# A transformer tower on one core: one-hot class gather widened from 8 to 128 rows, own buffers at the turn of a round, new order of pieces

## The chip, the core and the metric

The kernel runs on one core of a Trainium2 chip. The metric is the device time of one execution in microseconds. TensorE is called PE, VectorE DVE, ScalarE ACT, GpSimd POOL and SyncE SP. All data is float32, and a float32 matmul is shown by the trace as several matmul instructions (two for the shapes spoken of here).

## The reference

64 images of 3 x 224 x 224 are cut into 64 patches each; a linear layer makes 128-wide tokens, a class token is put in front, and all are multiplied by a position table. Then:

```python
h = tok(x)                              # 64 images x 65 tokens x 128
h = h + attn(layernorm(h))              # 4 layers: 8-head softmax averaged over heads, decay bias,
                                        # causal mask, second softmax, three norms, FF of 512
h = h + ffn(layernorm(h))               # experts: 16 experts, each takes its 8 best tokens of an image,
                                        # gelu MLP, weighted by the gate, scattered back
```

In the last step the gate is a softmax over 16 logits per token; for each image every expert takes the 8 tokens with the highest affinity, and what the expert makes of them is added back to those tokens' rows.

## The kernel before, in words

**Tiling.** Eight images make a stream's batch, four streams (`STREAMS`) run interleaved, and two rounds (`ITERS`) cover the 64 images. A batch is 520 tokens: four tiles of 128 patch tokens, and a fifth slot whose first 8 rows are the class tokens. Everything stays in on-chip memory; only pixels come in and only results go out.

**Stages.** A round of a stream is: `patch0..5` and `embed` (pixels to tokens, in `starts`), `init`, `rs0`, `init2` (the first norm: DVE statistics at L955 and L960, ACT's reciprocal root at L758 and L760, DVE's normalising at L968, PE transposes at L1294, ACT's copy to `xT` at L740), then four layers (`projq` to `norm3`), then the experts: `moe1` (residual add L1172 and statistics), `moe2` (normalise into `nn`, transpose, copy), `gate` (logits, L1457), `moe3`, `moe4` (top 8 by DVE, one-hot matrices `OH` and `OHc`), `oh` and `ohc` (one-hots transposed by PE at L1484 and L1493, copied by ACT to `OHT` at L902 and to `OHcT` at L909), `xin0` and `xin2` (the gather), `moe6a/b` (first expert matmuls, L1541), gelu, `moe7a/b` (L1551), `moe8`, `moe9` (scatter and sum), `store`. The expert stages `moe6` to `moe7` take two streams together.

**The gather.** Tokens are picked by multiplying with one-hot matrices. One `xin` piece is one bank of 512 columns: a matmul of the class rows and then two of 128 rows for the patch tokens. A stream has two pieces, so there are 16 in all, that is eight gathers of a stream. The class part reads 8 rows, since `OHcT` is a tensor of 8 partitions:

```python
mm(ps[:, :], nn[h][0:IMG, TILES, :], OHcT[:, 2 * D * t:2 * D * (t + 2)], start=True, stop=False)   # L1526
for k in range(2):
    ins = mm(ps[:, 2 * D * k:2 * D * (k + 1)], nn[h][:, t + k, :],                                  # L1528
             OHT[:, 2 * D * (t + k):2 * D * (t + k + 1)], start=False, stop=(k == 1))
```

**Buffers shared before.** `zT` is `xT`: the gate's transposed tokens are written to the stream's `xT`, so the next round's `init` has to come after this round's `gate`. `st[h]`, `mv[h]` and `rs[h]` hold the statistics of every norm of a stream, the next round's first norm among them, so `init` comes after `moe2`, which still reads them. `sc[h]` holds the small per-row factors of the mixes and of the class attention.

**Order.** Every engine has a queue in program order. `plan()` writes these orders when the kernel is built: each piece has a cost and a list of what it follows (`STEPS`), and of the pieces that can start first, the one with the smallest due time goes next. The due time comes from the round, stream and layer (`ROUND`, `SKEW`, `LAYER`, `FEED`), the depth of what a piece follows, and one number for each engine and piece (`FIRST`). Nothing is reordered on the chip; a piece that waits holds its engine's queue.

Of the kernel before, what the change touches and what calls it, by code (L numbers as in the profile page):

```python
# [11 lines left out]
ACT = mybir.ActivationFunctionType  # L12
# [6 lines left out]
D = 128  # L19
# [8 lines left out]
STREAMS = 4  # L28
# [32 lines left out]
def shape_constants():  # L61
# [19 lines left out]
    for t in range(TILES):  # L81
# [27 lines left out]
STEPS = {  # L109
    "init": "dve 1.4 | dve.moe2- dve.embed; pe .7 | dve.init2 pe.gate-; act .8 | pe.init",  # L110
    "rs0": "act .5 | dve.init",
# [85 lines left out]
PAIRED = ("moe6a", "moe6b", "moe7a", "moe7b")  # L197
SKEW, LAYER, ROUND, FEED = 98.6, -759.3, 963.4, 2886.8
HANDOVER = 0.15
FIRST = {  # L200
# [8 lines left out]
    },  # L209
    "act": {  # L210
# [6 lines left out]
    },  # L217
    "dve": {
# [7 lines left out]
    },  # L226
    "pool": {
        "cls1": 1114, "clsx": -568, "ffn": 2159, "keys": 994, "norm3": -2016, "sum0": 263, "sum1": -1066,
        "sum2": -1001, "sum3": 3441,
    },  # L230
# [184 lines left out]
def vit_kernel(nc, x_main, x_rest, wp_main, wp_rest, cls0, pos, const, wqk, w1, w2, lvec, rows, gate, ew1, ew2, evec, out):  # L415
    ctx = ExitStack()
    with ctx:
        def sb(name, shape, dt=F32):
            return ctx.enter_context(nc.sbuf_tensor(name, shape, dt))

        def each(name, shape):
            return [sb(f"{name}{h}", shape) for h in range(STREAMS)]
# [33 lines left out]
        starts = [sb(f"h0n{i}", [D, SLOTN, D]) for i in range(STARTS)]  # L456
        xT = each("xT", [D, WIDE])
        xn = each("xn", [D, SLOTN, D + 1])
        qT = shared("qT", [D, TOK])
# [22 lines left out]
        nm = each("nm", [D, SLOTN])  # L482
        sc = each("sc", [D, 16])

# [13 lines left out]
        OHT = sb("OHT", [D, SLOTS * D])  # L498
        OHcT = sb("OHcT", [IMG, SLOTS * D])
        gG = sb("gG", [D, IMG])  # L500
# [111 lines left out]

        N_SET = 1 + 4 + 2 * STREAMS
        N_WP = 4
# [49 lines left out]
        def _(pool):  # L664
            pool.memset(pixr[:], 1.0).then_inc(set_pool.sem, 1)

            for z in (qx[0], EX[0], EcT[0], xc[0], *r1, *LC):
                pool.memset(z[:], 0.0).then_inc(set_pool.sem, 1)
# [64 lines left out]
        def _(act):  # L733
# [21 lines left out]
            def rstd(it, key, h):  # L755
                u = rs_order[key]
                act.wait_ge(ln_mv.sem, ln_mv.at(st_order[key], 0))
                act.activation(rs[h][:], mv[h][:, :, 1], ACT.Ln, bias=c_("eps")).then_inc(ln_ve.sem, 1)  # L758
                act.wait_ge(ln_ve.sem, ln_ve.at(u, 0))
                act.activation(rs[h][:], rs[h][:], ACT.Exp, scale=-0.5).then_inc(ln_rs.sem, 1)  # L760

# [17 lines left out]
            for seg, it, h, l in schedule("act"):  # L779
# [103 lines left out]
                elif seg == "moe2":  # L883
                    for j in range(2):
                        evacuate(it, seg, h, l, f"T{j}", zT[h][:, cols(j)])
                elif seg == "moe3":
# [17 lines left out]
                elif seg == "ohc":  # L904
                    for u in range(2):
                        J = job(it, seg, h, l, f"ohc{u}")
                        act.wait_ge(J.filled, J.nth)
                        ps = J.bank
                        act.copy(OHcT[:].rearrange("p (i e s) -> p s i e", i=IMG, s=SLOTS)[:, 4 * u:4 * u + 4],  # L909
                                 ps[0:IMG, :].rearrange("p (s i e) -> p s i e", s=4, i=IMG)).then_inc(J.drained, 1)  # L910
# [19 lines left out]
        @block.vector  # L930
        def _(dve):
            for h in range(STREAMS):
                dve.memset(xT[h][:, TOK:WIDE], 0.0)
                dve.memset(xn[h][:, :, D:D + 1], 1.0)
# [15 lines left out]
            def statistics(it, seg, h, l, source, ready):  # L950
                u = st_order[(it, ROOT[seg], h, l)]
                for j in range(2):
                    ready(j)
                    for s in nat(j):
                        ins = dve.bn_stats(st[h][:, s, :], source[:, s, 0:D])  # L955
                    ins.then_inc(ln_st.sem, 1)
                for j in range(2):
                    dve.wait_ge(ln_st.sem, ln_st.at(u, 0, j + 1))
                    for s in nat(j):
                        ins = dve.bn_aggr(mv[h][:, s, :], st[h][:, s, :])  # L960
                    ins.then_inc(ln_mv.sem, 1)

            def normalise(it, seg, h, l, taken, source, dst, halves=2):
                done = z_half if seg == "norm2" else n_half if seg == "norm3" else ln_in
                dve.wait_ge(ln_rs.sem, ln_rs.at(rs_order[(it, ROOT[taken], h, l)], 0))
                for j in range(halves):
                    for s in nat(j):
                        ins = dve.tensor_scalar(dst[:, s, 0:D], source[:, s, 0:D], mv[h][:, s, 0:1], rs[h][:, s:s + 1],  # L968
                                                ALU.subtract, ALU.mult)
                    ins.then_inc(done.sem, 1)  # L970
# [23 lines left out]
            for seg, it, h, l in schedule("dve"):  # L994
# [89 lines left out]
                elif seg in ("mix3", "mix4"):  # L1084
# [4 lines left out]
                    v = ps[:, 0:2 * (D + 1)].rearrange("p (t d) -> p t d", t=2)  # L1089
                    dve.reciprocal(sc[h][:, 8 + 2 * j:10 + 2 * j], v[:, :, D]).then_inc(r_rec.sem, 1)  # L1090
                    dve.wait_ge(r_rec.sem, r_rec.at(it, n, j + 1))
                    for i in range(2):
                        t = 2 * j + i
                        ins = dve.scalar_tensor_tensor(r1[h][:, t, :], v[:, i, 0:D], sc[h][:, 8 + t:9 + t],
                                                       xn[h][:, t, 0:D], ALU.mult, ALU.add)
# [167 lines left out]
        def _(pe):  # L1263
# [36 lines left out]
            for seg, it, h, l in schedule("pe"):  # L1300
# [147 lines left out]
                elif seg == "gate":  # L1448
# [7 lines left out]
                    for s in range(SLOTN):  # L1456
                        ins = mm(ps[:, EXPERTS * s:EXPERTS * (s + 1)], zT[h][:, D * s:D * (s + 1)], gw[:],  # L1457
                                 start=True, stop=True)
# [36 lines left out]
                elif seg == "ohg":  # L1495
# [19 lines left out]
                    for i in range(IMG):  # L1515
                        ins = pe.transpose(ps[:, IMG * i:IMG * (i + 1)], OHcT[:, D * i:D * (i + 1)],
                                           ident[0:IMG, 0:IMG])
                    ins.then_inc(J.filled, 1)
                elif seg in ("xin0", "xin2"):
# [5 lines left out]
                    ps = J.bank  # L1525
                    mm(ps[:, :], nn[h][0:IMG, TILES, :], OHcT[:, 2 * D * t:2 * D * (t + 2)], start=True, stop=False)  # L1526
                    for k in range(2):
# [97 lines left out]
```

## Time and profile before

| | |
|---|---|
| runs, median (range) | 1139.74 us (1135.14 to 1140.19), 3 runs |
| the profiled execution, its own time | 1137.36 us |
| its span, first to last instruction | 1135.4 us |
| mean granted TensorE clock | 0.935 |
| busy, PE / ACT / DVE / POOL | 84% / 75% / 73% / 38% |
| matmuls of PE | 6360 |

Busy shares are means over stages. The granted clock is the part of the full TensorE clock that the chip allowed; 1.00 is 2.4 GHz, 0.50 is 1.2 GHz. A slice with a value between them holds some of each.

### The profile page before, as it was taken

To read this page: it belongs to the slowest core of one execution; us is meant where nothing else is said; L and a number is where in the kernel's file an instruction comes from. 1 tells how busy PE (TensorE), PEld (TensorE's weight loads), DVE (VectorE), ACT (ScalarE), POOL (GpSimd) and SP (SyncE) were. 2 spreads that over 40 slices of the span, in tenths; PEclk is the share of its full clock that TensorE was granted. 3 is DMA by queue.
4 is the path that set the end of the run, shared out by engine and by line. 5 is a ranking of instruction groups with operands and counts; after the bars stand their busy time and mean duration, and the time that the engine had idled before them with its cause. 6 is when DMAs were issued, how large, how long until landed. Compare 5 with 4: busy or idle time off the path is not lost.

```text
span 1135.4 us, 21626 instructions
## 1 busy us (share of the span) xinstructions
PE 952.7 (84%) x6360; PEld 650.5 (57%) x6360; DVE 833.5 (73%) x3059; ACT 849.2 (75%) x3529; POOL 428.6 (38%) x433
## 2 busy tenths in 40 slices
PE   6999999988887788888987887787877887879967
PEld 2444665555555565566744665555555565656736
DVE  0358678688988888995566688688888988887422
ACT  0466778789999989756666776899899999866333
POOL 1123344346555544423122334555446555422000
PEclk9999999999999989999878898899999999979768
DMA  8776442510000000010000000000000000000000
GB/s 291 248 245 216 154 163 59 163 35 2 1 1 1 1 2 1 30 59 1 1 21 1 1 21 1 1 1 1 1 1 1 2 1 1 2 1 1 5 15 20
DMA packets 35307, 50.34 MB, mean 44 GB/s; under 512 B 2040, under 2 KB 33017, under 8 KB 34809
## 3 DMA queue, kind: packets, MB, share of 16 engines
q1 hardware_dynamic: 32312, 42.91, 12.1%
q10 hardware_dynamic: 2880, 6.06, 1.6%
q8 instruction: 54, 0.88, 0.3%
q14 instruction: 61, 0.49, 0.1%
HBM read 46.83 MB, written 2.13 MB: 43 GB/s over the span
## 4 chain that ended last, share of the span: by engine, by line
ACT 31%; PE 30%; DVE 30%; issue 4%; POOL 3%; DMA 1%; ACTq 0%; DVEq 0%; POOLq 0%
ACT P L825 15%; PE pp L1273 6%; DVE st L955 5%; PE ring L1441 4%; DVE nn L1131 4%; DVE A L991 3%; PE ring L1429 3%; ACT hT L876 3%; PE ring L1528 2%; POOL P L677 2%; PE S L1344 2%; ACT xT L742 2%; PE ring L1526 2%; PE ring L1541 2%; DVE mx L1019 2%
## 5 line engine op out<-in xcount | busy, mean ns | idle before, releaser
L825 ACT ACTIVATE P<-S,mx 128x65 f32<-128x65 f32 x1024 | 304.3, 322 | 39.5 <-DVE mx L1019 38.4
L677 POOL TENSOR_TENSOR P<-P,sm 128x520 f32<-128x520 f32 x128 | 135.6, 1060 | 329.5 <-DVE sm L984 328.8
L825 ACT ACTIVATION_READ_ACCUMULATOR P<-S,mx 128x1 f32 x1024 | 218.8, 214 | 0.0
L1429 PE MATMUL ring<-xT,w1s 128*128 128x264 f32 (+1 forms) x512 | 153.0, 422 | 31.8 <-ACT qT L742 20.1
L1441 PE MATMUL ring<-w2s,hT 128*128 128x128 f32 (+1 forms) x1280 | 161.5, 280 | 0.8 <-ACT hT L876 0.8
L991 DVE TENSOR_REDUCE A<-P 128x65 f32<-128x520 f32 x128 | 137.5, 1074 | 28.2 <-POOL P L677 27.3
L1441 PEld LDWEIGHTS ring<-w2s,hT 128*128 128x128 f32 (+1 forms) x1280 | 144.4, 175 | 21.4 <-issue 9.4
L1273 PE MATMUL pp<-pix,wpm 128*128 128x512 f32 x288 | 133.9, 606 | 12.3 <-DMA pix<-x_main 10.1
L1344 PE MATMUL S<-kX,qT 64*64 64x260 f32 x1024 | 88.5, 416 | 57.7 <-ACT P L825 49.1
L1429 PEld LDWEIGHTS ring<-xT,w1s 128*128 128x128 f32 x512 | 93.8, 202 | 68.2 <-ACT qT L742 26.0
L876 ACT ACTIVATE hT<-ring,vec 128x256 f32<-128x256 f32 (+1 forms) x256 | 110.4, 487 | 10.1 <-PE ring L1429 9.9
L1019 DVE TENSOR_REDUCE mx<-S 128x8 f32<-128x520 f32 x128 | 86.9, 679 | 18.5 <-PE S L1344 18.5
L1273 PEld LDWEIGHTS pp<-pix,wpm 128*128 128x128 f32 x288 | 53.5, 193 | 68.1 <-issue 64.6
L720 POOL TENSOR_TENSOR nn<-r,row 128x640 f32<-128x640 f32 x32 | 49.8, 1557 | 103.7 <-ACT r L748 103.7
L1327 PE MATMUL ring<-xT,wq 128*128 128x256 f32 (+1 forms) x256 | 68.1, 403 | 21.7 <-ACT xT L742 9.9
L1344 PEld LDWEIGHTS S<-kX,qT 64*64 64x64 f32 x1024 | 27.7, 134 | 93.1 <-ACT P L825 68.5
L955 DVE BATCH_NORM_STATS2 st<-r 128x6 f32<-128x128 f32 x360 | 75.0, 269 | 0.3
L758 ACT ACTIVATE rs<-mv,cst 128x5 f32<-128x5 f32 x112 | 35.5, 317 | 49.4 <-DVE mv L960 49.4
L1327 PEld LDWEIGHTS ring<-xT,wq 128*128 128x128 f32 x256 | 46.1, 194 | 41.0 <-ACT xT L742 19.2
L714 POOL TENSOR_TENSOR xc<-xn,cst 8x516 f32<-8x516 f32 x32 | 33.6, 1050 | 90.4 <-PE ring L1403 61.1
L726 POOL TENSOR_TENSOR xn<-nn,row 128x640 f32<-128x640 f32 x32 | 49.5, 1547 | 41.6 <-ACT nn L748 34.9
L742 ACT ACTIVATE xT<-ring,vec 128x256 f32<-128x256 f32 x112 | 58.4, 586 | 3.1 <-PE ring L1294 3.1
(167 smaller groups left out, 1945.6 us busy)
## 6 DMA issues: line engine op xcount, KB each, us to landing
pix<-x_main SPq DMA_DIRECT2D x48, 768.0 KB, 4.5
out<-nn SPq DMA_DIRECT2D x16, 128.0 KB
row<-rows ACTq DMA_DIRECT2D x4, 384.0 KB, 4.6
wpm<-wp_main SPq DMA_DIRECT2D x1, 1152.0 KB
w1s<-w ACTq DMA_DIRECT2D x4, 256.0 KB, 4.9
w2s<-w ACTq DMA_DIRECT2D x4, 256.0 KB, 5.6
ew1s<-ew ACTq DMA_DIRECT2D x1, 1024.0 KB, 5.7
ew2s<-ew ACTq DMA_DIRECT2D x1, 1024.0 KB, 7.0
```

The source lines that it names most:

```text
L677: pool.tensor_tensor(P[g][:], P[g][:], sm[g][:].unsqueeze(2).broadcast_to([D, HEADS, SEQ]), ALU.mult).then_inc(p_mul.sem, 1)
L742: i = act.activation(dst, src, ACT.Identity, bias=bias, scale=scale)
L825: i = act.activation(P[g][:, k, :], S[:, k // 4, SEQ * (k % 4):SEQ * (k % 4 + 1)], ACT.Exp, bias=mx[g][:, k:k + 1], accum_out=sm[g][:, k:k ...
L876: act.activation(hT[h][:, f, cols(j)], ps[:, 0:width(j)], ACT.Relu, bias=v_(l, f"b1_{f}")).then_inc(J.drained, 1)
L955: ins = dve.bn_stats(st[h][:, s, :], source[:, s, 0:D])
L991: dve.tensor_reduce(A8[h][:, t, :], P[g][:].rearrange("p h k -> p k h"), X, ALU.add).then_inc(a_in.sem, 1)
L1019: dve.tensor_reduce(m2, s4, X, ALU.max, negate=True).then_inc(s_max.sem, 1)
L1273: ins = mm(pp[:], wpm[:, PIECE * part + k, :], pix[i][:, :, k, :], start=(part + k == 0), stop=False)
L1327: mm(ps[:, 0:width(j)], wq[:, l, "qk".index(what), :], xT[h][:, cols(j)], start=True, stop=True).then_inc(J.filled, 1)
L1344: ins = mm(S[PATCHES * a:PATCHES * (a + 1), b, 0:HROWS * SEQ], qT[h][half, PATCHES * i:PATCHES * (i + 1)], kX[h][half, i].rearrange("p h k ...
L1429: mm(ps[:, 0:width(j)], w1s[:, l, D * f:D * (f + 1)], zT[h][:, cols(j)], start=True, stop=True).then_inc(J.filled, 1)
L1441: ins = mm(ps[0:rows_, D * i:D * (i + 1)], hT[h][:, f, D * s:D * s + rows_], w2s[:, l, f, :], start=(f == 0), stop=(f == FF // D - 1))
```

## The change

The class one-hot matrix `OHcT` gets 128 partitions, set to zero once at the start by POOL; ACT still writes its first 8 rows, the `ohg` transposes still read 8, and the gather's class matmul reads all 128, with all 128 rows of slot 4 of `nn` on the other side. The gate's tokens get one buffer `gT`, shared by the streams, so that `init` no longer follows the last round's `gate`, while PE's `moe2` follows the previous stream's `gate`. The first norm of a round gets own statistics `st0`, `mv0`, `rs0`, shared by the streams, so that `init` follows `moe1` instead of `moe2`, and `norm1` follows the last round's `moe2`. The reciprocals of `mix3` and `mix4` go to `nm[h]`, and `sc[h]` shrinks from 16 columns to 6. All numbers of the order table change.

```diff
-    "init": "dve 1.4 | dve.moe2- dve.embed; pe .7 | dve.init2 pe.gate-; act .8 | pe.init",
+    "init": "dve 1.4 | dve.moe1- dve.embed <dve.init2; pe .7 | dve.init2; act .8 | pe.init",
-    "norm1": "dve 1.35 | dve.mix4 dve.mixc",
+    "norm1": "dve 1.35 | dve.mix4 dve.mixc dve.moe2-",
-    "moe2": "dve 1.4 | act.rsm; pe .8 | dve.moe2; act .7 | pe.moe2",
+    "moe2": "dve 1.4 | act.rsm; pe .8 | dve.moe2 <pe.gate; act .7 | pe.moe2",
-SKEW, LAYER, ROUND, FEED = 98.6, -759.3, 963.4, 2886.8
+SKEW, LAYER, ROUND, FEED = -10.2, -616.0, 561.4, 3581.4
 FIRST = {
...
-        "moe2": 1280, "moe3": -2809, "moe4": -2901, "moe6a": 2544, "moe6b": -1496, "moe7a": 1162, "moe7b": 2277,
+        "moe2": 1183, "moe3": -2724, "moe4": -5199, "moe6a": 1764, "moe6b": 966, "moe7a": -12, "moe7b": 2567,
...
+        gT = sb("gT", [D, WIDE])
...
-        sc = each("sc", [D, 16])
+        sc = each("sc", [D, 6])
+        st0 = sb("stI", [D, SLOTN, 6])
+        mv0 = sb("mvI", [D, SLOTN, 2])
+        rs0 = sb("rsI", [D, SLOTN])
...
-        OHcT = sb("OHcT", [IMG, SLOTS * D])
+        OHcT = sb("OHcT", [D, SLOTS * D])
...
-            for z in (qx[0], EX[0], EcT[0], xc[0], *r1, *LC):
+            for z in (qx[0], EX[0], EcT[0], xc[0], OHcT, *r1, *LC):
                 pool.memset(z[:], 0.0).then_inc(set_pool.sem, 1)
...
-                        evacuate(it, seg, h, l, f"T{j}", zT[h][:, cols(j)])
+                        evacuate(it, seg, h, l, f"T{j}", gT[:, cols(j)])
...
+            dve.memset(gT[:, TOK:WIDE], 0.0)
...
-                    dve.reciprocal(sc[h][:, 8 + 2 * j:10 + 2 * j], v[:, :, D]).then_inc(r_rec.sem, 1)
+                    dve.reciprocal(nm[h][:, 2 * j:2 * j + 2], v[:, :, D]).then_inc(r_rec.sem, 1)
...
-                    mm(ps[:, :], nn[h][0:IMG, TILES, :], OHcT[:, 2 * D * t:2 * D * (t + 2)], start=True, stop=False)
+                    mm(ps[:, :], nn[h][:, TILES, :], OHcT[:, 2 * D * t:2 * D * (t + 2)], start=True, stop=False)
```

## Rows read from the trace of the kernel before

**Rows 1.** The page: busy time of PE, and its granted clock in 40 slices.
```profile
PE 952.7 (84%) x6360; PEld 650.5 (57%) x6360; DVE 833.5 (73%) x3059; ACT 849.2 (75%) x3529; POOL 428.6 (38%) x433
...
PEclk9999999999999989999878898899999999979768
```
**Rows 2.** Stretches: layers, turn of the round, tail. Columns: the line "core 0".
```profile
core 0: us, PE busy (x) PEld busy (x) DVE busy (x) ACT busy (x) POOL busy (x), PEclk, DMA share, GB/s
360.00:480.00 120.00, 98.13 (x711) 68.99 (x710) 105.43 (x408) 107.61 (x489) 59.47 (x58) 0.97 0.01 2
...
508.00:564.00 56.00, 52.45 (x354) 39.69 (x354) 32.03 (x125) 37.43 (x118) 10.98 (x11) 0.88 0.00 1
...
1060.00:1100.00 40.00, 29.34 (x225) 21.94 (x224) 15.22 (x41) 14.40 (x23) 0.00 (x0) 0.80 0.06 14
```
**Rows 3.** Timeline of PE, 586 to 598 us: start, length, what.
```profile
587.80 2.04 PE L1526 MATMUL ring<-OHcT,nn 8*128 8x512 f32 x2 [1.72 <-ACT OHcT L909]
589.77 2.08 PE L1528 MATMUL ring<-OHT,nn 128*128 128x256 f32 x4
```
**Rows 4.** Timeline of PE, 505 to 515 us.
```profile
506.98 1.09 PE L1526 MATMUL ring<-OHcT,nn 8*128 8x512 f32 x2 [0.21 <-ACT OHcT L909]
508.00 1.13 PE L1528 MATMUL ring<-OHT,nn 128*128 128x256 f32 x4
```
**Rows 5.** The six low spells of the clock that hold a gather.
```profile
536.00:551.00 15.00, 15.00 (x69) 11.13 (x68) 7.89 (x27) 7.49 (x37) 1.26 (x2) 0.54 0.00 1
587.00:598.00 11.00, 10.20 (x33) 4.68 (x34) 2.62 (x7) 6.24 (x25) 1.06 (x1) 0.54 0.01 1
615.00:629.00 14.00, 14.00 (x57) 8.39 (x59) 5.67 (x16) 8.03 (x39) 2.11 (x2) 0.51 0.01 2
...
1048.00:1063.00 15.00, 15.00 (x63) 11.36 (x62) 7.93 (x31) 4.20 (x10) 2.98 (x2) 0.54 0.00 0
1086.00:1104.00 18.00, 13.98 (x56) 8.05 (x55) 4.31 (x15) 5.07 (x7) 0.00 (x0) 0.53 0.00 0
1106.00:1117.00 11.00, 11.00 (x43) 7.26 (x42) 1.67 (x4) 3.60 (x4) 0.00 (x0) 0.53 0.01 1
```
**Rows 6.** A low spell without a gather, in slices of one microsecond.
```profile
396.00:397.00 1.00, 0.86 (x3) 0.80 (x4) 0.70 (x1) 0.97 (x4) 0.66 (x3) 0.82 0.00 0
397.00:398.00 1.00, 1.00 (x3) 0.70 (x3) 1.00 (x4) 0.88 (x4) 0.14 (x1) 0.50 0.00 0
398.00:399.00 1.00, 1.00 (x5) 0.89 (x4) 1.00 (x4) 0.60 (x2) 1.00 (x2) 0.50 0.07 16
399.00:400.00 1.00, 1.00 (x7) 1.00 (x6) 1.00 (x7) 1.00 (x3) 0.61 (x1) 0.50 0.00 0
400.00:401.00 1.00, 1.00 (x10) 0.97 (x9) 1.00 (x8) 0.91 (x3) 0.00 (x0) 0.98 0.00 0
```
**Rows 7.** Groups by form: busy and mean of one, then idle before.
```profile
L1528 PE MATMUL ring<-OHT,nn 128*128 128x256 f32 x64 | 28.6, 592 | 0.0
...
L1526 PE MATMUL ring<-OHcT,nn 8*128 8x512 f32 x32 | 25.5, 890 | 12.2 <-ACT OHcT L909 9.8 <-ACT xT L740 2.5
```
**Rows 8.** The chain that ended last: start, length, what.
```profile
587.80 2.04 PE ring L1526 x2
```
**Rows 9.** Timeline of DVE, 465 to 600 us.
```profile
488.73 1.36 DVE L968 TENSOR_SCALAR xn<-h0n,mv,rs 128x128 f32<-128x128 f32 x5
```
**Rows 10.** Timeline of PE, 465 to 560 us.
```profile
488.96 1.26 PE L1457 MATMUL ring<-gw,xT 128*128 128x16 f32 x10 [1.46 <-DVE h0n L1000]
...
523.46 0.60 PE L1294 MATMUL ring<-cst,xn 128*128 128x128 f32 x4
```
**Rows 11.** Timeline of POOL, 0 to 60 us.
```profile
2.53 2.34 POOL L668 MEMSET r<- 128x640 f32 x4
...
34.30 1.04 POOL L714 TENSOR_TENSOR xc<-xn,cst 8x516 f32<-8x516 f32 x1 [29.18 <-DVE xn L968]
```
**Rows 12.** Timeline of DVE, 0 to 60 us.
```profile
16.04 1.09 DVE L946 TENSOR_TENSOR h0n<-moe 8x128 f32<-8x128 f32 x5 [13.81 <-DMA wq<-wqk]
```

More of the change, by code:

```diff
@@ L201 @@
     "pe": {
[7 rows of a table removed]
[7 rows of a table added]
     },
     "act": {
[6 rows of a table removed]
[5 rows of a table added]
     },
     "dve": {
[7 rows of a table removed]
[7 rows of a table added]
     },
     "pool": {
-        "cls1": 1114, "clsx": -568, "ffn": 2159, "keys": 994, "norm3": -2016, "sum0": 263, "sum1": -1066,
-        "sum2": -1001, "sum3": 3441,
+        "cls1": 3201, "clsx": -1909, "ffn": 1259, "keys": 1946, "norm3": -4261, "sum0": 2542, "sum1": -1755,
+        "sum2": -120, "sum3": 5097,
     },
@@ L611, in width @@
             return CHUNK if j == 0 else TOK - CHUNK
-        N_SET = 1 + 4 + 2 * STREAMS
+        N_SET = 1 + 5 + 2 * STREAMS
         N_WP = 4
@@ L757, in rstd @@
                 act.wait_ge(ln_mv.sem, ln_mv.at(st_order[key], 0))
-                act.activation(rs[h][:], mv[h][:, :, 1], ACT.Ln, bias=c_("eps")).then_inc(ln_ve.sem, 1)
+                m, r = (mv0, rs0) if key[1] == "rs0" else (mv[h], rs[h])
+                act.activation(r[:], m[:, :, 1], ACT.Ln, bias=c_("eps")).then_inc(ln_ve.sem, 1)
                 act.wait_ge(ln_ve.sem, ln_ve.at(u, 0))
-                act.activation(rs[h][:], rs[h][:], ACT.Exp, scale=-0.5).then_inc(ln_rs.sem, 1)
+                act.activation(r[:], r[:], ACT.Exp, scale=-0.5).then_inc(ln_rs.sem, 1)
             act.wait_ge(pix_in[PIX - 1].sem, pix_in[PIX - 1].at(1, 0))
@@ L908, in _ @@
                         ps = J.bank
-                        act.copy(OHcT[:].rearrange("p (i e s) -> p s i e", i=IMG, s=SLOTS)[:, 4 * u:4 * u + 4],
+                        act.copy(OHcT[0:IMG, :].rearrange("p (i e s) -> p s i e", i=IMG, s=SLOTS)[:, 4 * u:4 * u + 4],
                                  ps[0:IMG, :].rearrange("p (s i e) -> p s i e", s=4, i=IMG)).then_inc(J.drained, 1)
@@ L951, in statistics @@
                 u = st_order[(it, ROOT[seg], h, l)]
+                s6, m = (st0, mv0) if seg == "init" else (st[h], mv[h])
                 for j in range(2):
@@ L954, in statistics @@
                     for s in nat(j):
-                        ins = dve.bn_stats(st[h][:, s, :], source[:, s, 0:D])
+                        ins = dve.bn_stats(s6[:, s, :], source[:, s, 0:D])
                     ins.then_inc(ln_st.sem, 1)
@@ L959, in statistics @@
                     for s in nat(j):
-                        ins = dve.bn_aggr(mv[h][:, s, :], st[h][:, s, :])
+                        ins = dve.bn_aggr(m[:, s, :], s6[:, s, :])
                     ins.then_inc(ln_mv.sem, 1)
@@ L965, in normalise @@
                 dve.wait_ge(ln_rs.sem, ln_rs.at(rs_order[(it, ROOT[taken], h, l)], 0))
+                m, r = (mv0, rs0) if seg == "init2" else (mv[h], rs[h])
                 for j in range(halves):
                     for s in nat(j):
-                        ins = dve.tensor_scalar(dst[:, s, 0:D], source[:, s, 0:D], mv[h][:, s, 0:1], rs[h][:, s:s + 1],
+                        ins = dve.tensor_scalar(dst[:, s, 0:D], source[:, s, 0:D], m[:, s, 0:1], r[:, s:s + 1],
                                                 ALU.subtract, ALU.mult)
@@ L1093, in _ @@
                         t = 2 * j + i
-                        ins = dve.scalar_tensor_tensor(r1[h][:, t, :], v[:, i, 0:D], sc[h][:, 8 + t:9 + t],
+                        ins = dve.scalar_tensor_tensor(r1[h][:, t, :], v[:, i, 0:D], nm[h][:, t:t + 1],
                                                        xn[h][:, t, 0:D], ALU.mult, ALU.add)
@@ L1456, in _ @@
                     for s in range(SLOTN):
-                        ins = mm(ps[:, EXPERTS * s:EXPERTS * (s + 1)], zT[h][:, D * s:D * (s + 1)], gw[:],
+                        ins = mm(ps[:, EXPERTS * s:EXPERTS * (s + 1)], gT[:, D * s:D * (s + 1)], gw[:],
                                  start=True, stop=True)
@@ L1515, in _ @@
                     for i in range(IMG):
-                        ins = pe.transpose(ps[:, IMG * i:IMG * (i + 1)], OHcT[:, D * i:D * (i + 1)],
+                        ins = pe.transpose(ps[:, IMG * i:IMG * (i + 1)], OHcT[0:IMG, D * i:D * (i + 1)],
                                            ident[0:IMG, 0:IMG])
```

37 rows, old and new, of the table FIRST are left out of this document.

## The prediction

> **What bounds the kernel now.** I read the page first. PE is the busiest engine, with 952.7 us of 1135.4, but ACT and DVE are close behind, and none is at its limit over the whole span [rows 1]. What stands out is the clock line: nines, with digits of 6 to 8 from the fifteenth slice on, thickest at the middle and at the end. The mean granted clock is 0.935, so half-clock time amounts to 2 x (1 - 0.935) x 1135.4 = about 148 us. Second, busy time by stretch [rows 2]. In the layers (360 to 480 us) ACT is busy 107.6 of 120 us and DVE 105.4, PE 98.1 at a clock of 0.97: ACT and DVE set the pace, with gaps. At the turn of the round (508 to 564 us) PE is busy 52.5 of 56 us at a clock of only 0.88, while ACT has 37.4 and DVE 32.0: PE is the bound, and a slow one. In the tail (1060 to 1100 us) POOL is idle and nothing else is left to fill in, at a clock of 0.80. Third, who is on the chain that ended last: in the low stretch from 587.8 us it goes through the 8-row class part of the gather, 2.04 us of PE [rows 8].
>
> Fourth, PE's own timeline. There are eight gathers, each of two pieces. In two of them the parts take 1.09 and 1.13 us [rows 4]; in the other six all parts, or all but the first, take 2.0 to 2.1 us [rows 3]. The reader is to see one computation at two prices. The means say the same: 890 ns for the class matmul and 592 ns for the patch matmuls, against 545 and 283 ns a piece at full clock [rows 4, 7].
>
> **Why the clock stays low.** A spell begins after PE has idled; before the row at 587.80 it idled 1.72 us waiting for ACT's copy of the class one-hots [rows 3]. What differs is the way back. In the spell from 396 us PE does 128-row work, is busy throughout, and the clock is back at full in the fifth slice; the low time, 2 x (1 - clock) summed, is 0.36 + 3 x 1.0 + 0.04 = 3.4 us [rows 6]. Of the 21 low spells that slices of 1 us show, ten are of this kind and length; five more hold idle time of PE. The six spells with a gather are different: PE is busy 15.00 of 15 us, 10.20 of 11, 14.00 of 14, 15.00 of 15 and 11.00 of 11, and still the clock is near 0.5 all along; the sixth has an idle part (13.98 of 18) [rows 5]. In them, half of the gather's time goes to matmuls whose operands have 8 rows; in the short spells PE did 128-row work. I take that as the difference: with the gather in 128 rows, its spells become short ones.
>
> A rule speaks against that. The Trainium skill (TensorE: Matmul & The Clock Gate, Part 1) explains the throttle by how busy the PE has been lately and lets sustained busy time release it. By that rule alone an 8-row matmul is busy like any other, widening it changes nothing, and this term would be 0 us instead of the 20 below; the trace shows busy PE and a half clock side by side for 14 us, so I side with the rows.
>
> **The change part by part.**
>
> *The gather with 128 rows.* The instruction count is the same (32 class matmuls of 512 columns), and at full clock the 8-row form costs what the columns cost: 1.09 us for two of 512, against 1.13 us for four 128-row ones of 256 [rows 4]. So no direct cost. The gain is the clock. If each spell with a gather shrinks to the 3.4 us of low time of the spell in rows 6, PE saves half of the rest. Low times from rows 5: 15 x 0.92 = 13.8, 11 x 0.92 = 10.1, 14 x 0.98 = 13.7, 15 x 0.92 = 13.8, and 11 x 0.94 = 10.3. Savings: 5.2, 3.4, 5.2 (the middle, 13.8 us together), 5.2 and 3.5. In the spell from 1086 us only the gather counts, since PE idles afterwards: at half clock its four parts take about 8.2 us, at full clock 4.4 [rows 3, 4], minus 1.7 for the first low stretch, so 2.1. Tail: 5.2 + 2.1 + 3.5 = 10.8 us.
>
> What of it lies on the path: in the tail all of it, since no other stream has work to put in [rows 2]. In the middle PE is busy 52.5 of 56 us and the chain goes through the gather [rows 2, 8], yet ACT and DVE follow closely behind with softmaxes that queue in their own order, so I take 0.7 of it, between 0.4 and 1: 9.7 us. Sum: 20.5 us.
>
> Bounds: if the spells from 536, 1048 and 1106 us don't begin at all (there the first class part still ran at full clock, and the fall came right behind it), another 3 x 1.7 = 5.1 us, and with the whole of the middle 4.1 more: 30. If the clock comes back after twice the low time of rows 6, 6 x 1.7 = 10.2 us less, and with 0.4 of the middle 10.2 + 4.1 less: 6.
>
> *The zeroing of `OHcT`.* One more POOL memset of 128 x 1024; four of 128 x 640 take 2.34 us, so about 1.0 us. POOL then has nothing until 34.3 us [rows 11]. Hidden; without that cover, 1 us. `gT` needs one memset of 120 columns on DVE, inside its 13.81 us of waiting for the first weights [rows 12]. Zero.
>
> *`gT` and the own statistics.* They remove two orders at the one turn of a round: `init` behind `gate` and behind `moe2`. Were these the limit? Stream 0's first norm of round two was done at 488.73 + 1.36 = 490.1 us, and its `gate` at 490.2 [rows 9, 10]; its transposes came only at 523.46 [rows 10]. So for 33 us neither buffer held it; PE's queue did, being full. The direct gain is 0. What is late next is PE itself, whatever comes first. The added order (PE's `moe2` behind the previous stream's `gate`) costs 0 too: stream 0's `gate` took 1.26 us at 488.96 [rows 10], and if it had to be awaited as a whole, that is all there is to wait. No waiting instruction is added; both sit in one queue in any case. In the first round none of this exists. `norm1` behind the last round's `moe2`: a layer later, nothing.
>
> *`nm` for `sc`.* Same instruction, same shape: 0.
>
> *The new order.* This is the part that no row prices. Every number of the table moves, so the queues of all engines differ, in the layers too. Bounds from both sides: at the turn ACT idles 56 - 37.4 = 18.6 us beside PE's slow stretch [rows 2]; a better mix of round one's end with round two's start could use most of that, say 15 us. The other way, the layers have ACT idle 12.4 of 120 us [rows 2]; an order that makes ACT wait a fourth more over the roughly 480 us of layer work with that picture costs 12.4 x 4 x 0.25 = 12 us, and one that is worse by half 25. Neither end is nearer; I take 0.
>
> **Sum.** 1137.4 - 20.5 = 1116.9, say 1117 us. The span is 1135.4 and 2.0 us lie around it, which stay. The profiled execution is 2.4 us below the median of the runs and inside their range.
>
> **The rivals.**
>
> *Rows count for nothing* (chance 0.13). The clock follows busy time, or idle time before it, whatever the rows are, as the page named above has it. Then the low spells stay, L1526 keeps its 890 ns, and what is left is the order: 1137 us, give or take 8. For it: every spell starts at an idle. Against it: the 14 us spells with a busy PE [rows 5] beside the short one [rows 6].
>
> *The turn gains as well* (0.15). Clock as forecast, and the new order lets round two's first layers run beside the experts of round one, taking 11 of the 15 us: 1106 us. For it: 33 us between a ready norm and its transposes [rows 9, 10], and ACT and DVE a third and more idle at the turn [rows 2]. Against it: PE was full, so only the time that the clock gives back can be filled.
>
> *The order costs more than the clock gives* (0.12). Place: the ACT queue in the layers, where softmax exponentials, the reciprocal roots and feed-forward drains share one order, with 107.6 of 120 us busy [rows 2]. A root or drain put behind a softmax piece that waits for its scores delays its stream. There are 32 passes (4 layers, 4 streams, 2 rounds); the point of decision is 20.5 / 32 = 0.64 us a pass. At 1.0 us a pass it is 32 - 20.5 = 11.5 us slower: 1149 us. For it: the whole table is new. Against it: four streams cover each other's delays, and a delay shows in the end only if all wait.
>
> *The forecast* (0.60): 1117 us, own range 1100 to 1131.
>
> **How the numbers follow.** A measurement of this kernel tells 0.5%, about 6 us, from no change. Forecast and second rival are wholly faster: 0.75. The first rival splits into 0.04 faster, 0.06 same and 0.03 slower; the third into 0.03 same and 0.09 slower. Faster 0.79, same 0.09, slower 0.12. The range takes in the forecast's bounds, the second rival down to 1095 us, and at the top the first rival's middle, 1138 us; the third rival and the outer half of the first are left out, under 2 in 10.
>
> **What would show it.** Right: L1526 with 128 rows at a mean near 600 to 700 ns instead of 890, L1528 below 420 instead of 592; spells with a gather no longer than 5 or 6 slices of 1 us; mean clock about 0.955 to 0.965; PE's busy sum down by 20 to 30 us; the tail from the last layer's end about 10 us shorter. Wrong: spells of 11 to 15 us with a busy PE again (first rival); ACT busy less than 107 of 120 us in the layers (third); or a fall of the time with the clock unchanged, which would make the order the cause and not the rows.

## The result and the profile after

The changed kernel takes 1085.96 us (median of 4 runs, 1084.05 to 1089.45) against 1139.74 us (4 runs too): a ratio of 0.955, 95% interval 0.952 to 0.959, so 4.5% faster. The forecast was 1117 us, its range 1095 to 1138: the gain is 54 us, where 20.5 had been worked out from the profiled execution.

The page of the changed kernel, busy time and clock:

```profile
PE 912.1 (84%) x6360; PEld 627.3 (58%) x6360; DVE 826.1 (76%) x3060; ACT 845.4 (78%) x3529; POOL 429.5 (40%) x434
...
PEclk9999999999999999999999999999999999979888
```

Against [rows 1], PE has the same 6360 matmuls and is busy 40.6 us less; the digits of 7 and 8 in the middle of the clock line are gone, those at the end remain. The mean clock is 0.972. Low time, summed as 2 x (1 - clock) over slices of 1 us, is 61 us instead of 148 (an estimate from the rounded clock of each slice).

The groups of the gather and of the expert matmuls, by form:

```profile
L1533 PE MATMUL ring<-OHcT,nn 128*128 128x512 f32 x32 | 19.2, 684 | 10.3 <-ACT OHcT L913 7.3 <-ACT gT L743 2.0 <-ACT qT L745 1.0
L1535 PE MATMUL ring<-OHT,nn 128*128 128x256 f32 x64 | 18.0, 408 | 0.0
L1548 PE MATMUL ring<-moe,ew1s 128*128 128x128 f32 x128 | 16.2, 280 | 2.0 <-DVE h0n L1007 1.3 <-ACT moe L920 0.7
```

890 ns became 684, 592 became 408 [rows 7]. The last gather on PE's timeline, and slices of 1 us around it:

```profile
1058.16 2.05 PE L1533 MATMUL ring<-OHcT,nn 128*128 128x512 f32 x2 [1.55 <-ACT OHcT L913]
1060.00 1.88 PE L1535 MATMUL ring<-OHT,nn 128*128 128x256 f32 x4
1061.71 1.03 PE L1533 MATMUL ring<-OHcT,nn 128*128 128x512 f32 x2
```

```profile
1060.00:1061.00 1.00, 1.00 (x4) 0.81 (x3) 0.00 (x0) 0.00 (x0) 0.00 (x0) 0.50 0.00 0
1061.00:1062.00 1.00, 1.00 (x4) 0.73 (x3) 0.00 (x0) 0.08 (x1) 0.00 (x0) 0.64 0.00 0
1062.00:1063.00 1.00, 1.00 (x4) 0.57 (x3) 0.00 (x0) 0.94 (x1) 0.00 (x0) 1.00 0.00 0
```

The gather still starts at half clock after an idle wait, but now the clock comes back inside it, where all four parts were slow before [rows 3]. In PE's timeline only two of the eight gathers still have slow parts, where six had them. Then the stretches that answer to [rows 2]:

```profile
508.00:564.00 56.00, 44.95 (x362) 34.38 (x362) 41.86 (x151) 43.43 (x147) 17.11 (x18) 0.99 0.01 1
360.00:480.00 120.00, 100.36 (x710) 69.38 (x709) 105.50 (x407) 106.99 (x482) 61.43 (x60) 0.99 0.06 16
```

At the turn PE works 45.0 us, near full clock, instead of 52.5 at 0.88, and ACT and DVE got busier, 43.4 and 41.9 us instead of 37.4 and 32.0. So in the same 56 us more of the layers' work is done; the layers themselves (360 to 480 us) are as before. Where the 50.1 us of span went shows best at one piece that every pass through a layer has once, POOL's first multiply of `ffn`. Of its 32 starts, before, the 17th (the first of round two) and the 21st (the first of its second layer):

```profile
644.39 1.55 POOL L720 TENSOR_TENSOR nn<-r,row 128x640 f32<-128x640 f32 x1 [4.20 <-ACT r L748]
...
750.89 1.54 POOL L720 TENSOR_TENSOR nn<-r,row 128x640 f32<-128x640 f32 x1 [3.60 <-ACT r L748]
```

and after, the 17th, 18th and 21st:

```profile
603.79 2.51 POOL L723 TENSOR_TENSOR nn<-r,row 128x640 f32<-128x640 f32 x1 [4.71 <-ACT r L751]
624.45 1.55 POOL L723 TENSOR_TENSOR nn<-r,row 128x640 f32<-128x640 f32 x1 [2.42 <-ACT r L751]
...
715.67 1.54 POOL L723 TENSOR_TENSOR nn<-r,row 128x640 f32<-128x640 f32 x1 [3.87 <-ACT r L751]
```

By the first, round two is 41 us ahead, by the 21st 35 us. The 32nd is at 1030 us before and 989 after, the end at 1135.4 and 1085.3. So of 50.1 us, 35 are won by the time round two's second layer starts, 6 in the layers behind it, and 9 in the tail. The 16th start, the last of round one, is only 2 us earlier (509.6 against 511.5), so 33 of the 35 are won at the turn itself. The forecast had 9.7 and 10.8 at the turn and in the tail. The tail came near; the turn brought more than three times as much.

The zeroing of the one-hots took 0.95 us at the start, in POOL's idle time, as expected:

```profile
2.53 0.95 POOL L671 MEMSET OHcT<- 128x1024 f32 x1
```

### The profile page after: what moved, and what is told of

Same layout as the page of the kernel before. It is cut to its first block, busy times and chain, and to the rows that moved or that the text cites. A ratio compares the mean times of both kernels' runs of the same rounds, so it can differ in the third digit from the quotient of the medians.

```text
span 1085.3 us, 21628 instructions
## 1 busy us (share of the span) xinstructions
PE 912.1 (84%) x6360; PEld 627.3 (58%) x6360; DVE 826.1 (76%) x3060; ACT 845.4 (78%) x3529; POOL 429.5 (40%) x434
## 4 chain that ended last, share of the span: by engine, by line
ACT 37%; DVE 30%; PE 23%; issue 4%; POOL 3%; DMA 1%; ACTq 0%; SPq 0%; POOLq 0%; DVEq 0%
ACT P L829 16%; PE pp L1280 6%; DVE st L961 5%; DVE nn L1138 4%; DVE A L998 4%; ACT hT L880 3%; POOL P L680 2%; ACT r L751 2%; ACT xT L745 2%; PE ring L1436 2%; DVE r L975 2%; PE ring L1448 2%; PE S L1351 2%; ACT nn L751 2%; DVE nn L1130 2%
## 5 line engine op out<-in xcount | busy, mean ns | idle before, releaser
L829 ACT ACTIVATION_READ_ACCUMULATOR P<-S,mx 128x1 f32 x1024 | 213.7, 209 | 0.0
L1436 PE MATMUL ring<-xT,w1s 128*128 128x264 f32 (+1 forms) x512 | 147.5, 408 | 26.8 <-ACT qT L745 24.0
L1448 PE MATMUL ring<-w2s,hT 128*128 128x128 f32 (+1 forms) x1280 | 158.3, 277 | 0.5 <-ACT Pc L840 0.5
L998 DVE TENSOR_REDUCE A<-P 128x65 f32<-128x520 f32 x128 | 138.0, 1078 | 23.7 <-POOL P L680 22.5
L1448 PEld LDWEIGHTS ring<-w2s,hT 128*128 128x128 f32 (+1 forms) x1280 | 140.2, 171 | 21.6 <-issue 10.9
L1436 PEld LDWEIGHTS ring<-xT,w1s 128*128 128x128 f32 x512 | 91.3, 196 | 62.1 <-ACT qT L745 31.5
L880 ACT ACTIVATE hT<-ring,vec 128x256 f32<-128x256 f32 (+1 forms) x256 | 107.8, 474 | 9.1 <-PE ring L1436 9.0
L762 ACT ACTIVATE rs<-mv,cst 128x5 f32<-128x5 f32 x104 | 32.9, 316 | 43.0 <-DVE mv L966 42.8
```

Of the source, the lines that this page charges most:

```text
L829: i = act.activation(P[g][:, k, :], S[:, k // 4, SEQ * (k % 4):SEQ * (k % 4 + 1)], ACT.Exp, bias=mx[g][:, k:k + 1], accum_out=sm[g][:, k:k ...
L880: act.activation(hT[h][:, f, cols(j)], ps[:, 0:width(j)], ACT.Relu, bias=v_(l, f"b1_{f}")).then_inc(J.drained, 1)
L998: dve.tensor_reduce(A8[h][:, t, :], P[g][:].rearrange("p h k -> p k h"), X, ALU.add).then_inc(a_in.sem, 1)
L1436: mm(ps[:, 0:width(j)], w1s[:, l, D * f:D * (f + 1)], zT[h][:, cols(j)], start=True, stop=True).then_inc(J.filled, 1)
L1448: ins = mm(ps[0:rows_, D * i:D * (i + 1)], hT[h][:, f, D * s:D * s + rows_], w2s[:, l, f, :], start=(f == 0), stop=(f == FF // D - 1))
```

## The experiments

Two questions: does the clock follow the rows, and where does the rest come from, the numbers of the order table or the buffers? Each run's "before" is the kernel before, measured beside it on the same chip. The changed kernel's own ratio was 0.955 and, measured once more, 0.958; so where runs from different chips are compared, some 3 us are not told from nothing.

**Rows alone.** The kernel before, with 128 partitions for the class one-hots.

```diff
-        OHcT = sb("OHcT", [IMG, SLOTS * D])
+        OHcT = sb("OHcT", [D, SLOTS * D])
...
-                    mm(ps[:, :], nn[h][0:IMG, TILES, :], OHcT[:, 2 * D * t:2 * D * (t + 2)], start=True, stop=False)
+                    mm(ps[:, :], nn[h][:, TILES, :], OHcT[:, 2 * D * t:2 * D * (t + 2)], start=True, stop=False)
```

> The kernel before with the class part of the gather in 128 rows and nothing else. Theory A (8-row matmuls keep the clock low, 128-row ones let it come back): low clock time falls from about 148 to about 90 us, the time by 15 to 25 us, to 1115 to 1125. Theory B (the clock rose in the changed kernel because its new order leaves PE fewer idle gaps; rows count for nothing): no change, 1134 to 1142, mean clock 0.935, class matmul mean near 890 ns.

Measured: 1115.96 us against 1137.06, ratio 0.982 (0.980 to 0.983), clock 0.954, low time 102 us. Theory A holds: 21.1 us, where the forecast's term was 20.5. B falls, which said that rows count for nothing. The class matmul's mean fell to 750 ns and the expert matmuls' from 353 to 280. One gather in its tail, from PE's timeline:

```profile
1071.38 1.10 PE L1526 MATMUL ring<-OHcT,nn 128*128 128x512 f32 x2 [1.75 <-ACT OHcT L909]
1072.31 1.03 PE L1528 MATMUL ring<-OHT,nn 128*128 128x256 f32 x4
```

**All but the rows.** The changed kernel with the matmul reading 8 rows again.

```diff
-                    mm(ps[:, :], nn[h][:, TILES, :], OHcT[:, 2 * D * t:2 * D * (t + 2)], start=True, stop=False)
+                    mm(ps[:, :], nn[h][0:IMG, TILES, :], OHcT[0:IMG, 2 * D * t:2 * D * (t + 2)], start=True, stop=False)
```

> The changed kernel with the class part of the gather back at 8 rows; buffers and order stay new. Theory A: the clock falls back in the gathers, 15 to 30 us slower than the changed kernel, 1101 to 1116 us, mean clock 0.945 to 0.955. Theory B: as the changed kernel, 1084 to 1089 us, clock 0.97.

Measured: 1101.49 us, ratio 0.969 (0.968 to 0.971), clock 0.953, low time 103 us. So beside the new order the rows are worth 15.5 us, and the rest of the change 35.6. A part of theory B is true all the same: with 8 rows the new order alone brought low time from 148 down to 103 us and PE's busy time from 952.7 to 932.4 us. So part of what the order gains can come through the clock too; how much is not shown. In its tail the clock was low from 1050 to 1081 us without a break, through two gathers; here is the second:

```profile
1067.54 2.04 PE L1533 MATMUL ring<-OHcT,nn 8*128 8x512 f32 x2 [1.55 <-ACT OHcT L913]
1069.51 2.07 PE L1535 MATMUL ring<-OHT,nn 128*128 128x256 f32 x4
1071.51 2.07 PE L1533 MATMUL ring<-OHcT,nn 8*128 8x512 f32 x2
1073.51 2.08 PE L1535 MATMUL ring<-OHT,nn 128*128 128x256 f32 x4
```

Same wait of 1.55 us before it as in the changed kernel's gather at 1058.16; there the third part is back to 1.03 us, here all four stay at half clock.

**32 rows.** As before, with `0:32` for `0:IMG`.

> The changed kernel with the class part of the gather in 32 rows instead of 128. If the clock takes 32 rows like 128, 1084 to 1089 us and a clock of 0.97; if it takes them like 8 rows, 1099 to 1104 us and a clock of 0.953.

Measured: 1099.19 us (1097.39 to 1105.65): as with 8 rows. The profiled execution is the slowest one, with clock 0.950 and low time 109 us; the other four had 0.956. A gather of its tail, which begins at full clock and falls to half while PE works on:

```profile
1071.60 1.09 PE L1533 MATMUL ring<-OHcT,nn 32*128 32x512 f32 x2 [1.87 <-ACT OHcT L913]
1072.62 2.05 PE L1535 MATMUL ring<-OHT,nn 128*128 128x256 f32 x4
1074.60 2.07 PE L1533 MATMUL ring<-OHcT,nn 32*128 32x512 f32 x2
1076.60 2.08 PE L1535 MATMUL ring<-OHT,nn 128*128 128x256 f32 x4
```

**Numbers alone.** The kernel before with the new `SKEW`, `LAYER`, `ROUND`, `FEED` and `FIRST`.

```diff
-SKEW, LAYER, ROUND, FEED = 98.6, -759.3, 963.4, 2886.8
+SKEW, LAYER, ROUND, FEED = -10.2, -616.0, 561.4, 3581.4
 FIRST = {
...
```

> The kernel before (8 rows, old buffers, old list of what follows what) with the new numbers of the order table. Theory C (the rest of the gain is the order in general, layers included): 15 to 35 us faster than before, 1105 to 1125. Theory D (the rest needs the buffers, since only they let a stream start round two early): within 8 us of before, 1131 to 1148.

Measured: 1122.06 us (1116.82 to 1127.34), ratio 0.987 (0.983 to 0.991): 15.0 us. That is the lower edge of theory C's gain; D, whose range began at 1131 us, falls. The profile has a low time of 124 us instead of 148, with 8 rows as before.

**Buffers alone.** The changed kernel with 8 rows and the old numbers; the buffers and the list of what follows what stay new.

> 8 rows, old numbers, but the own buffers for the gate's tokens and the first norm's statistics, with the new list of what follows what. Theory C: within 6 us of before. Theory D: the queues let round two's norms and transposes go earlier by themselves, 15 to 30 us faster, 1110 to 1125. My prediction's step (direct gain 0) gives 1134 to 1142.

Measured: 1191.11 us, ratio 1.046 (1.043 to 1.049): 54 us slower, which no theory had. The mean clock fell to 0.904, low time rose to 229 us. The multiply's 19th to 22nd start:

```profile
700.80 1.76 POOL L724 TENSOR_TENSOR nn<-r,row 128x640 f32<-128x640 f32 x1 [1.24 <-ACT r L752]
732.19 1.54 POOL L724 TENSOR_TENSOR nn<-r,row 128x640 f32<-128x640 f32 x1 [0.19 <-ACT r L752]
735.31 1.53 POOL L724 TENSOR_TENSOR nn<-r,row 128x640 f32<-128x640 f32 x1
781.06 1.83 POOL L724 TENSOR_TENSOR nn<-r,row 128x640 f32<-128x640 f32 x1
```

They are 31, 3 and 46 us apart, where the changed kernel has 22, 24 and 25. From the 21st to the 32nd start it takes 341 us, against 279 before. The table below has it 16 us ahead at the 21st, but that start follows the 20th after only 3 us; at the 22nd it is 5 us behind (781 against 776).

**Only the four general numbers.** The kernel before with the new `SKEW`, `LAYER`, `ROUND` and `FEED` and the old number for each piece.

> The kernel before with only the four numbers for stream, layer, round and feed new; the number of each piece stays old. If the earlier start of round two comes from these four (the distance of a round to a layer is smaller), 8 to 15 us faster than before, 1122 to 1130 us; if it comes from the single pieces, within 5 us of before or slower.

Measured: 1190.10 us, ratio 1.047 (1.043 to 1.052), at a clock of 0.905. Neither expectation had this: the four numbers that belong to a gain of 15 us in the whole table cost 54 us beside the old numbers of the pieces. The pieces' numbers without these four were not run.

**Without the gate's own buffer.** The changed kernel with the gate's tokens in `zT[h]`, and in the list `pe.gate-` back for `init` and `<pe.gate` taken from `moe2`.

```diff
-                        evacuate(it, seg, h, l, f"T{j}", gT[:, cols(j)])
+                        evacuate(it, seg, h, l, f"T{j}", zT[h][:, cols(j)])
```

> The changed kernel, but the gate's tokens are in the stream's own transposed buffer again, so that round two's first transposes follow round one's gate; statistics stay apart. Earlier runs put the two buffers together at about 20 us, all of it between the last pass of round one and the fifth of round two. Theory E (the buffer for the gate's tokens carries it): 10 to 22 us slower than the changed kernel, 1096 to 1108 us. Theory F (the statistics carry it): within 5 us of 1086.

Measured: 1086.09 us, ratio to before 0.955 (0.951 to 0.960), the changed kernel's own. With this table, `gT` is worth nothing.

**Without the first norm's own statistics.**

```diff
-    "init": "dve 1.4 | dve.moe1- dve.embed <dve.init2; ...
+    "init": "dve 1.4 | dve.moe2- dve.embed; ...
-                s6, m = (st0, mv0) if seg == "init" else (st[h], mv[h])
+                s6, m = st[h], mv[h]
```

> The changed kernel, but a round's first norm shares the stream's statistics again, so that it follows the experts' norm; the gate's buffer stays. Theory E: within 5 us of 1086. Theory F: 10 to 22 us slower, 1096 to 1108 us.

Measured: 1107.79 us, ratio 0.975 (0.971 to 0.980): 22 us slower than the changed kernel. Theory F: the statistics carry it.

**The statistics' tensors without their order.** The changed kernel with the tensors as they are and only the list as in the run before this one, so that the queues take its order.

> The changed kernel with the first norm's own statistics kept as tensors, but the list of what follows what as if they were shared (the first norm follows the experts' norm), so that every queue has the order of the run without them. If the buffer acts only through the order that it permits, the time is that of the run without it, 1104 to 1111 us. If the separate tensors help by themselves (a wait less), 1086 to 1095.

Measured: 1105.71 us, ratio 0.974 (0.971 to 0.977). So the tensors by themselves bring nothing; what brings 20 us is the order that they permit. The 17th and 18th start of the multiply in this run:

```profile
601.86 1.54 POOL L723 TENSOR_TENSOR nn<-r,row 128x640 f32<-128x640 f32 x1
660.84 1.54 POOL L723 TENSOR_TENSOR nn<-r,row 128x640 f32<-128x640 f32 x1
```

Round two's first stream is as early as in the changed kernel, but the second follows after 59 us instead of 21.

**Spare work in the tail.** The changed kernel with two matmuls of 128x512 per stream that nobody reads, for the last two streams; the second, the same three lines, stands behind the transposes of the class one-hots.

```diff
+                    if it + 1 == ITERS and h > 1:
+                        pe.wait_ge(patch_out.sem, patch_out.at(it, STREAMS - 1))
+                        mm(pp[:], ident, w1s[:, 0, :], start=True, stop=True)
```

> The changed kernel with two spare 128x512 matmuls into the idle patch bank per stream for the last two streams of the last round, while PE waits in the tail; their result is read by nobody. If idle waits alone bring the clock down there, the low time in the tail (about 23 us from 1020 us on) falls by half and the time by 3 to 5 us, 1081 to 1083; if the spare work only gets in the way, 1086 to 1090.

Measured: 1083.76 us, ratio 0.955 (0.950 to 0.960). Low time in the profile is 45 us, in the tail 14.5 instead of 23.3: less than the half that was expected, and the time lies between the two ranges. The run again, beside the changed kernel:

> The changed kernel with the two spare matmuls per stream in the tail again, in five rounds beside the changed kernel on the same chip. If the 2 us seen before are real, its ratio is 0.2% below that of the changed kernel; if they were scatter, the same.

> The changed kernel itself, as the partner of the run before and of the other two: 1084 to 1089 us.

Measured: 1084.02 us, ratio 0.955 (0.953 to 0.957), and for the changed kernel 1088.86 us (1084.23 to 1091.60), 0.958 (0.956 to 0.961). The low spell of 10.2 us in the last streams' gathers shrank to one of 3.4, but the intervals overlap: a gain of 2 to 5 us, as the two pairs of medians have it, is likely and not shown.

**All runs by stage**, from the multiply's starts and the low time (in us of each run's own profile):

| run | rows | numbers | own statistics' order | 17th | 21st | 32nd | span | low time |
|---|---|---|---|---|---|---|---|---|
| before | 8 | old | no | 644 | 751 | 1030 | 1135.4 | 148 |
| rows alone | 128 | old | no | 632 | 738 | 1017 | 1113.2 | 102 |
| numbers alone | 8 | new | no | 605 | 740 | 1014 | 1119.5 | 124 |
| buffers alone | 8 | old | yes | 609 | 735 | 1076 | 1190.3 | 229 |
| all but rows | 8 | new | yes | 608 | 721 | 994 | 1099.1 | 103 |
| statistics' tensors, old list | 128 | new | no | 602 | 734 | 1007 | 1105.0 | 80 |
| after | 128 | new | yes | 604 | 716 | 989 | 1085.3 | 61 |

The last column shows that the clock and the order are not two separate sums: the rows alone take 46 us off the low time, the new order alone (all but rows) 45, both together 87.

## Why the prediction was wrong

**What held.** The rows: 20.5 us were worked out and 21.1 measured alone. The split was a little off, since the turn gave 13 us instead of 9.7 and the tail 9 instead of 10.8. The near hit owes something to luck. The spells that hold a gather shrank by more than was worked out, from 79 us of low time to 20 in PE's slices; the spells without one, which the sum left alone, grew by 12 us. So low time of the rows alone fell to 102 us, not to the 90 that stood in the expectation, and PE's busy time by 23.7 us, where the savings had added up to 24.6. The rule named from the Trainium skill (TensorE: Matmul & The Clock Gate, Part 1), that a busy PE is what releases the clock, does not fit the traces as I read it: with 8 or with 32 rows PE is busy through a whole gather at half clock, while with 128 rows it comes back inside the gather. The rival that rested on it is refuted by three runs: 21.1 us with the rows alone, 15.5 lost without them, and nothing to speak of with 32. The zeroing lay in idle time and `gT` was worth nothing, as said; `nm` had no run of its own.

**The step that failed** is "the new order: I take 0", with bounds of -15 and +12 or +25 us, together with "the direct gain is 0" for the statistics. The numbers alone give 15.0 us, and the order that the own statistics permit gives 20.6 more on top of them (1122.1 to 1101.5 at 8 rows, and 1105.7 to 1086.0 at 128). These 35.6 us are more than twice the bound on that side. The split holds in this sequence only: the new buffers and their list with the old numbers cost 54 us.

Two things went wrong in it. First, I asked of the buffers only whether they were a wait of stream 0, and found that PE's queue held it for 33 us [rows 9, 10]. That was true, and the wrong question where a program orders its queues by a plan: a line in the list of what follows what decides where pieces are queued, even if nothing ever waits at it. The pair of runs with and without the own statistics' order, on the same tensors, shows that by its 20 us. Looking at one stream at the turn doesn't find it. The last stream's first transposes of round two, before:

```profile
605.89 0.66 PE L1294 MATMUL ring<-cst,xn 128*128 128x128 f32 x4
```

and after:

```profile
567.30 0.60 PE L1301 MATMUL ring<-cst,xn 128*128 128x128 f32 x4
```

That is 39 us, where stream 0 moved 16. But this is no sign of the gain by itself. Without the order of the own statistics, in the run that is 22 us slower, the last stream's come earlier still:

```profile
550.89 0.60 PE L1301 MATMUL ring<-cst,xn 128*128 128x128 f32 x4
```

and in the numbers alone at 553 us. There all four streams start soon, and the second one's multiply still comes 59 to 61 us behind the first. Second, the bound of 15 us came from ACT's idle time in one window of 56 us. But the turn is longer. From 500 to 680 us ACT is busy 127.0 us before and 146.9 after (its busy time is the fourth figure behind the window's length):

```profile
500.00:680.00 180.00, 155.14 (x1102) 110.72 (x1102) 125.14 (x434) 127.01 (x464) 44.52 (x46) 0.86 0.03 7
500.00:680.00 180.00, 150.72 (x1237) 113.47 (x1235) 138.28 (x493) 146.90 (x560) 59.03 (x59) 0.97 0.03 7
```

The softmax exponentials alone, in three windows (16 instructions make one tile; before, then after):

```profile
500.00:560.00 60.00, 7.19 (x48) 0.89 0.00 1
560.00:620.00 60.00, 17.49 (x114) 0.82 0.05 11
620.00:680.00 60.00, 14.79 (x96) 0.87 0.04 10
```

```profile
500.00:560.00 60.00, 9.85 (x64) 1.00 0.01 2
560.00:620.00 60.00, 19.79 (x128) 0.91 0.05 10
620.00:680.00 60.00, 19.18 (x125) 1.00 0.04 10
```

In these 180 us ACT gets through 317 of them instead of 258, nearly four tiles more, about one pass of a stream through a layer. ACT idled 53 of the 180 us before, so the room was larger than the 18.6 us of the one window, and I should have taken the bound from the first to the last expert piece of round one. The numbers alone don't fill it (257 of them, ACT busy 128.5 us); with the own statistics' order as well, still at 8 rows, it is 297 and 140.8.

**The rivals.** The second (the turn gains as well) is nearest to what happened. Its mechanism, layers of round two beside the experts of round one, is seen in the part that comes with the own statistics' order; the 15 us of the numbers alone come without it. Its size, 11 us, is a third of what came. The argument against it, that "only the time that the clock gives back can be filled", is too narrow: with 8 rows the new order gains 35.6 us, and PE's busy time falls by 20.3. The third, that an order may cost more than the clock gives, did not occur in this change, but its price was no fancy: the buffers with the old numbers cost 54 us, and so do the new general numbers with the old ones of the pieces. Its estimate of 32 us for a bad order was low.

**What stays open.** Which pieces of the order make the 35.6 us is not shown, nor how much of it is clock and how much overlap. With the new numbers the place of the 20 us is known: the 18th pass comes 21 us behind the 17th with the order that the own statistics permit, and 59 to 61 without it. With the old numbers that gap tells something else: it is 25 us before, and 70 in the buffers alone, with that order. Whether a table fitted to the kernel without own statistics would reach the same time was not tried, so the 20 us are what the buffer gives with this table.

## What to carry to other kernels

Where a clock stays low while TensorE is busy, look at the rows of the matmuls in the spell: widening a narrow one with zeros cost nothing here and gave 21 us. Where queues are filled by a planner, a removed dependency must be priced by what the new order may do at the whole transition, and both signs are open: the same buffers gave 20 us with the new numbers and cost 54 with the old ones. Look at the clock as well: with the same 8-row matmuls, low time ran from 103 to 229 us here by order and buffers alone. Change buffers and order table together, and test each half only to learn.

## What the runs showed of the hardware

Matmuls of 512 columns took the same 1.09 to 1.10 us a pair with 8, 32 or 128 rows at full clock; the extra rows hold only zeros in the one-hots. What differed was the clock: over the profiled executions 0.953 on the mean with 8 rows, 0.950 with 32 (0.956 in its other four), and 0.972 with 128, in the same order of work. That 32 rows would be no better than 8, I had not expected.
